# Experts of a mixture: which of two matrix products is split into fp32r passes

## What was changed

Gate and up are computed from fp32r parts in three passes each: ScalarE copies the raw matrix to a high part (two buffers), and VectorE writes the low part over the raw matrix in its set. x is split the same way. Down is one plain f32 product from the raw matrix, and its input is copied once. The splits of expert e + 1 are made during expert e.

```diff
+    at_lo = [Arena(nc, at) for at in sets_at]      # the places of the six raw sets
+    gate_lo = [at.put(f"e_gate_lo{i}", [P, KT, F], F32R) for i, at in enumerate(at_lo)]
+    up_lo = [at.put(f"e_up_lo{i}", [P, KT, F], F32R) for i, at in enumerate(at_lo)]
...
-                need(sp, down_ready, e - R + 1)
+                need(sp, down_done, e - R + 1)
                 load_down(sp, a, weights[u], e, down_loaded[u])
...
             def down(e):
                 pe.wait_ge(ht_ready, e + 1)
-                pe.wait_ge(down_ready, e + 1)
+                need(pe, down_loaded[e % R], 32 * loads_of(e))
                 need(pe, y_ready, e - 1)
-                product3(pe, m.bank[YB[b]][:, :],
-                         [(ht_hi[b][0:r, k, :], ht_lo[b][0:r, k, :], down_hi[b][0:r, k, :], down_lo[b][0:r, k, :])
-                          for k, r in enumerate(rows)]).then_inc(down_done, 1)
+                for k, r in enumerate(rows):
+                    last = pe.matmul(m.bank[YB[e % 2]][:, :], ht[e % 2][0:r, k, :], w_down[e % R][0:r, k, :],
+                                     start=(k == 0), stop=(k == GF - 1))
+                last.then_inc(down_done, 1)
+            def project(e, w_hi, w_lo, bank, done):
+                product3(pe, bank[:, 0:F], [(xt_hi[e % 2][:, k, :], xt_lo[e % 2][:, k, :], w_hi[:, k, :], w_lo[:, k, :])
+                                            for k in range(KT)]).then_inc(done, 1)
...
-                need(pe, gu_loaded[e % R], 32 * loads_of(e))
                 need(pe, hidden_ready, e - 1)
-                for w, bank, done in ((w_gate, GATEB, gate_done), (w_up, UPB, up_done)):
-                    for k in range(KT):
-                        last = pe.matmul(m.bank[bank[e % 2]][:, 0:F], xt[e % 2][:, k, :], w[e % R][:, k, :],
-                                         start=(k == 0), stop=(k == KT - 1))
-                    last.then_inc(done, 1)
+                pe.wait_ge(gate_lo_ready, e + 1)
+                project(e, gate_hi[e % 2], gate_lo[e % R], m.bank[GATEB[e % 2]], gate_done)
+                pe.wait_ge(up_lo_ready, e + 1)
+                project(e, up_hi[e % 2], up_lo[e % R], m.bank[UPB[e % 2]], up_done)
... ScalarE (gate_to_hi, up_to_hi: need gu_loaded of e, then one ACT.Copy of 128 x 1408)
+            gate_to_hi(0)
+            up_to_hi(0)
+            x_to_hi(0)
             for e in range(E):
+                if e + 1 < E:
+                    x_to_hi(e + 1)
+                    gate_to_hi(e + 1)
                 act.wait_ge(gate_done, e + 1)
                 need(act, hidden_ready, e - 1)
                 act.activation(silu[e % 2][:, :], m.bank[GATEB[e % 2]][:, 0:F], ACT.Silu).then_inc(silu_ready, 1)
-                for p, k in TILES:
-                    last = act.activation(down_hi[e % 2][p, k, :], w_down[e % R][p, k, :], ACT.Copy)
-                last.then_inc(down_hi_ready, 1)
+                if e + 1 < E:
+                    up_to_hi(e + 1)
                 if e >= 1:
                     weigh(e - 1)
...
-                    last = act.activation(ht_hi[e % 2][p, k, :], turned_hidden[p, k, :], ACT.Copy)
-                last.then_inc(ht_hi_ready, 1)
+                    last = act.activation(ht[e % 2][p, k, :], turned_hidden[p, k, :], ACT.Copy)
+                last.then_inc(ht_ready, 1)
... VectorE (x_to_lo, gate_to_lo, up_to_lo: one subtraction each, after the high part)
             for e in range(E):
                 if e + 1 < E:
-                    copy_x(e + 1)
+                    x_to_lo(e + 1)
                 if e + AHEAD < E:
                     copy_row_in(e + AHEAD)
                 copy_row_out(e)
+                if e + 1 < E:
+                    gate_to_lo(e + 1)
                 dve.wait_ge(silu_ready, e + 1)
                 dve.wait_ge(up_done, e + 1)
                 need(dve, h_turned, e - 1)
                 dve.tensor_tensor(hidden[e % 2][:, :], silu[e % 2][:, :], m.bank[UPB[e % 2]][:, 0:F],
                                   ALU.mult).then_inc(hidden_ready, 1)
-                ... the subtractions that made down_lo and ht_lo
+                if e + 1 < E:
+                    up_to_lo(e + 1)
```

More of the change, by code:

```diff
@@ L1938, in experts_phase @@
     w_gate, w_up, w_down = zip(*weights)
+    sets_at = [m.stage_at, m.after_slots, m.after_slots + WEIGHT_SET, m.rows_at] + [
+        m.after_slots + (2 + i) * WEIGHT_SET for i in range(R - PREFETCHED)]
+    at_lo = [Arena(nc, at) for at in sets_at]
+    gate_lo = [at.put(f"e_gate_lo{i}", [P, KT, F], F32R) for i, at in enumerate(at_lo)]
+    up_lo = [at.put(f"e_up_lo{i}", [P, KT, F], F32R) for i, at in enumerate(at_lo)]
     row_in = [stage_rest.put(f"row_in{i}", [P, 1], U32) for i in range(AHEAD)]
@@ L1942, in experts_phase @@
     xg = [(stage_rest if i < 3 else rows_rest if i < 6 else arena).put(f"xg{i}", [P, XS], F32) for i in range(AHEAD)]
-    xt = [arena.put(f"xgt{i}", [P, KT, P], F32) for i in range(2)]
+    xt_hi = [arena.put(f"xgt_hi{i}", [P, KT, P], F32R) for i in range(2)]
+    xt_lo = [arena.put(f"xgt_lo{i}", [P, KT, P], F32R) for i in range(2)]
     silu = [arena.put(f"e_silu{i}", [P, F], F32) for i in range(2)]
     hidden = [arena.put(f"e_hidden{i}", [P, F], F32) for i in range(2)]
[L1946 to L1949, removed]
+    ht = [arena.put(f"e_ht{i}", [P, GF, P], F32) for i in range(2)]
+    gate_hi = [arena.put(f"e_gate_hi{i}", [P, KT, F], F32R) for i in range(2)]
+    up_hi = [arena.put(f"e_up_hi{i}", [P, KT, F], F32R) for i in range(2)]
     TILES = ((slice(0, P), slice(0, GF - 1)), (slice(0, rows[GF - 1]), slice(GF - 1, GF)))
@@ L1960, in experts_phase @@
     gathered = [s(f"gathered{i}") for i in range(AHEAD)]
-    row_in_ready, row_out_ready, x_turned, xt_ready = s("row_in_ready"), s("row_out_ready"), s("e_x_turned"), s("e_xt_ready")
+    row_in_ready, row_out_ready, x_turned = s("row_in_ready"), s("row_out_ready"), s("e_x_turned")
+    xt_hi_ready, xt_ready = s("e_xt_hi_ready"), s("e_xt_ready")
     gate_done, up_done, silu_ready, hidden_ready = s("e_gate_done"), s("e_up_done"), s("e_silu_ready"), s("e_hidden_ready")
-    down_hi_ready, down_ready, ht_hi_ready = s("e_down_hi_ready"), s("e_down_ready"), s("e_ht_hi_ready")
+    gate_hi_ready, gate_lo_ready = s("e_gate_hi_ready"), s("e_gate_lo_ready")
+    up_hi_ready, up_lo_ready = s("e_up_hi_ready"), s("e_up_lo_ready")
     h_turned, ht_ready, down_done, y_ready = s("e_h_turned"), s("e_ht_ready"), s("e_down_done"), s("e_y_ready")
@@ L2018, in down @@
                 pe.wait_ge(ht_ready, e + 1)
-                pe.wait_ge(down_ready, e + 1)
+                need(pe, down_loaded[e % R], 32 * loads_of(e))
                 need(pe, y_ready, e - 1)
-                b = e % 2
-                product3(pe, m.bank[YB[b]][:, :],
-                         [(ht_hi[b][0:r, k, :], ht_lo[b][0:r, k, :], down_hi[b][0:r, k, :], down_lo[b][0:r, k, :])
-                          for k, r in enumerate(rows)]).then_inc(down_done, 1)
+                for k, r in enumerate(rows):
[5 more added lines that the diff above has]
+                                            for k in range(KT)]).then_inc(done, 1)
             turn_x(0)
@@ L2054, in weigh, with x_to_hi, gate_to_hi, up_to_hi @@
                                scale=xg[e % AHEAD][:, D + e:D + e + 1]).then_inc(y_ready, 1)
+            def x_to_hi(e):
+                act.wait_ge(x_turned, e + 1)
+                need(act, up_done, e - 1)
+                act.activation(xt_hi[e % 2][:, :, :], m.bank[XB][:, :].rearrange("p (k n) -> p k n", k=KT),
+                               ACT.Copy).then_inc(xt_hi_ready, 1)
+            def gate_to_hi(e):
+                need(act, gu_loaded[e % R], 32 * loads_of(e))
+                need(act, gate_done, e - 1)
+                act.activation(gate_hi[e % 2][:, :, :], w_gate[e % R][:, :, :], ACT.Copy).then_inc(gate_hi_ready, 1)
+            def up_to_hi(e):
+                need(act, gu_loaded[e % R], 32 * loads_of(e))
+                need(act, up_done, e - 1)
+                act.activation(up_hi[e % 2][:, :, :], w_up[e % R][:, :, :], ACT.Copy).then_inc(up_hi_ready, 1)
+            gate_to_hi(0)
+            up_to_hi(0)
+            x_to_hi(0)
             for e in range(E):
+                if e + 1 < E:
+                    x_to_hi(e + 1)
+                    gate_to_hi(e + 1)
                 act.wait_ge(gate_done, e + 1)
@@ L2059, in _ @@
                 act.activation(silu[e % 2][:, :], m.bank[GATEB[e % 2]][:, 0:F], ACT.Silu).then_inc(silu_ready, 1)
-                need(act, down_loaded[e % R], 32 * loads_of(e))
-                need(act, down_done, e - 1)
-                for p, k in TILES:
-                    last = act.activation(down_hi[e % 2][p, k, :], w_down[e % R][p, k, :], ACT.Copy)
-                last.then_inc(down_hi_ready, 1)
+                if e + 1 < E:
+                    up_to_hi(e + 1)
                 if e >= 1:
@@ L2067, in _ @@
                 act.wait_ge(h_turned, e + 1)
+                need(act, down_done, e - 1)
```

(24 more changed lines are left out.)

## What the kernel has to compute

```python
g = silu(einsum('ech,ehf->ecf', buf, w_gate))     # buf: the tokens of each expert
u = einsum('ech,ehf->ecf', buf, w_up)
d = einsum('ecf,efh->ech', g * u, w_down)
# each token adds topk_w * d of its experts to its row
```

## The kernel as it stood

| what | before |
|---|---|
| device time, median of 3 | 1811.92 us |
| span of the profiled execution (its own device time is not listed) | 1799.4 us |
| TensorE busy over the span | 1662.0 us (92%) |
| expert stage, 1600 to 1700 us of the span: TensorE, VectorE, ScalarE busy | 100.0, 46.8, 40.3 us |
| same stretch: DMA share, rate, granted clock | 1.03, 352 GB/s, 1.00 |
| plain f32 gate and up products, each | 459 ns x512 each matrix |
| the low part of w_down, VectorE; the high part, ScalarE | 950 ns, 832 ns, x128 each |
| scatter-add: issue on GpSimd; DMA to landing | median 1577 ns; 2.0/6.2/9.0 us min/median/max |
| TensorE busy 1772 to 1782; 1782 to 1792 | 8.47; 0.62 us |

### One profiled run, no edit

The page is one execution under the profiler, slowest core; times in us unless marked ns, Lnnn a source line. Parts: engine busy times, 40 slices in busy tenths (PEclk is TensorE's granted clock), DMA queues, the critical chain, the costliest instruction groups (busy, mean ns, idle before and its releaser), DMA issues. The chain is left out here.

```text
span 1799.4 us, 22628 instructions
## 1 busy us (share of the span) xinstructions
PE 1662.0 (92%) x7201; PEld 1177.9 (65%) x7201; DVE 1103.2 (61%) x2382; ACT 703.2 (39%) x1330; POOL 587.6 (33%) x859
## 2 busy tenths in 40 slices
PE   6997899999989899999967999999699999999995
PEld 5886454555547677777755767677477777777774
DVE  5444766666736778787878567797544444444442
ACT  3211455555552455555442142212044334433442
POOL 3001333433551334444445051121133333333322
PEclk9998799999999999999988999999899999999998
DMA  7344456556623500000010031102799999999994
GB/s 253 115 141 134 139 159 156 160 161 162 164 70 108 188 1 1 1 1 1 1 59 33 0 119 51 47 21 72 254 325 354 338 357 351 345 345 350 353 354 91
DMA packets 120679, 284.83 MB, mean 158 GB/s; under 512 B 23472, under 2 KB 35248, under 8 KB 120304
## 3 DMA queue, kind: packets, MB, share of 16 engines
q1 hardware_dynamic: 106224, 247.71, 40.0%
q0 software_dynamic: 14336, 35.66, 9.0%
HBM read 224.03 MB, written 54.69 MB: 155 GB/s over the span
## 5 line engine op out<-in xcount | busy, mean ns | idle before, releaser
L897 ACT ACTIVATE probs<-bank 128x512 f32<-128x512 f32 (+3 forms) x384 | 167.6, 503 | 185.4 <-PE bank L840 183.9
L2000 POOL DMA_INDIRECT out_x<-e_y,row_out x64 | 104.0, 1626 | 316.4 <-DMA out_x<-e_y,row_out 174.1
L2035 PE MATMUL bank<-w_gate,xgt 128*128 128x352 f32 x512 | 163.7, 463 | 0.0
L2035 PE MATMUL bank<-w_up,xgt 128*128 128x352 f32 x512 | 161.9, 459 | 0.0
L2101 DVE TENSOR_TENSOR e_hidden<-e_silu,bank 128x352 f32<-128x352 f32 x64 | 33.4, 522 | 201.4 <-issue 181.6
L815 PE MATMUL bank<-k_stack,q_stack 96*128 96x512 f32 (+2 forms) x360 | 136.2, 391 | 22.2 <-DMA k_stack<-qk_parts 11.8
L1200 PE MATMUL bank<-ln_xt_hi,gu_codes 128*128 128x512 f32 x352 | 145.6, 414 | 10.8 <-DVE gate_sum L1273 5.3
L854 PE MATMUL bank<-probs,v_ones 128*64 128x512 f32 (+3 forms) x768 | 142.1, 506 | 6.7 <-POOL probs L764 6.7
L940 DVE CUSTOM_DVE_ANT_0 masked_scores<-bank,wide_mask 128x128 bf16<-128x128 f32 (+1 forms) x240 | 109.3, 482 | 63.5 <-PE bank L815 62.8
L840 PE MATMUL bank<-q_stack,k_stack 98*128 98x512 f32 (+3 forms) x384 | 141.0, 382 | 2.1 <-ACT probs L897 1.8
L764 POOL TENSOR_SCALAR_AFFINE_SELECT probs<-probs 128x128 f32<-128x128 f32 x256 | 77.9, 321 | 196.5 <-ACT probs L897 192.4
(11 more groups left out here) (261 smaller groups left out, 3842.2 us busy)
## 6 DMA issues: line engine op xcount, KB each, us to landing
w_gate<-in_w_gate SPq DMA_DIRECT2D x64, 704.0 KB, 6.7
w_up<-in_w_up SPq DMA_DIRECT2D x64, 704.0 KB, 7.8
w_down<-in_w_down SPq DMA_DIRECT2D x64, 512.0 KB, 8.7
q_stack<-qk_parts SPq DMA_DIRECT2D x96, 128.0 KB, 3.8
k_stack<-qk_parts SPq DMA_DIRECT2D x96, 128.0 KB, 4.0
w_down<-in_w_down SPq DMA_DIRECT2D x64, 192.0 KB, 10.0
qk_parts<-qk_stage_hi SPq DMA_DIRECT2D x32, 256.0 KB, 2.0
qk_parts<-qk_stage_lo SPq DMA_DIRECT2D x32, 256.0 KB, 2.3
```

The lines of the kernel that those rows point to most:

```text
L897: act.activation(probs[u % PROBS][:, 0:cols], m.bank[EXPB[u % 3]][:, 0:cols], ACT.Exp, scale=scale).then_inc(exp_ready, 1)
L2000: pool.indirect_dma_start(out=a["out"][:, :], out_offset=bass.IndirectOffsetOnAxis(ap=row_out[e % YS][:, :], axis=0), in_=y[e % YS][:, :], ...
L2035: last = pe.matmul(m.bank[bank[e % 2]][:, 0:F], xt[e % 2][:, k, :], w[e % R][:, k, :], start=(k == 0), stop=(k == KT - 1))
```

## Expected

The prediction took the serial chain of scatter-adds, 7.80 us each, not TensorE, as the bound; with the first add perhaps 1 us earlier and a microsecond around the last two adds, 1811.9 - 2 = 1810 us, range 1798 to 1824.

## Timing with the edit

Slower: a run takes 0.77% more time than it did.

| what | before | after |
|---|---|---|
| device time, median | 1813.38 us (4 runs, 1809.47 to 1818.39) | 1826.33 us (4 runs, 1820.73 to 1832.23) |
| ratio, 95% interval | | 1.0077, 1.0044 to 1.011 |
| span of the profiled execution (after: its device time 1820.73) | 1799.4 us | 1819.0 us |
| first to last scatter-add issued | 481.9 us | 494.9 us |
| adds 0 to 57, mean distance | 7.80 us | 8.03 us |

The account below looks back on a forecast made before the run.

Parts of the forecast that it names:

- TensorE's gain: Expert stage, TensorE: faster gate and up, slower down; period 7.63 to 7.35 us, 18 us over 64 experts if TensorE set the end.
- The end is set by the chain of adds, not by TensorE: Scatter-adds into out_x run one after another, 7.80 us each over 57 intervals, slower than TensorE, so they set the end.
- TensorE would use up the lead of its weights and then stall: Expert stage: each add releases the weights six experts on, so a faster TensorE runs ahead, uses up that lead and stalls.
- The first add about 1 us earlier: Start of the expert stage: perhaps 1 us gained, shorter products against the extra splits of the first rows.
- After the last weight load the adds are 5.6 to 7 us apart whatever TensorE does: End of the expert stage: adds after the last load keep distances of 5.6 to 7 us, independent of TensorE.
- The distance of the adds: Chain of scatter-adds: 7.80 us apart; ScalarE (about 5.2 us per expert) and VectorE (4.8) stay under 7.8.
- 7.8 us as 1.57 of issue and 6.2 of landing: Each scatter-add into out_x: 1.57 us issue and 6.2 us median landing make 7.8 us per add.
- The strongest way to slower: Late load or split delays TensorE, longer VectorE copies slow GpSimd's issue 0.2 us; chain 8.0 per expert, 1825 us; slower 0.24.

## Afterwards

### Why the prediction was wrong

The main cause of the measured 0.77% is this: the change gave VectorE a long subtraction with both inputs in SBUF directly behind the copy of row_out, the row numbers of an add, and that copy waits for an earlier scatter-add to land. The same landing starts GpSimd's next add 0.8 us later, when the subtraction has begun, and the add's issue (GpSimd's work to start the transfer) then takes 2.34 us instead of 1.57. The adds run one after another and set the end of the kernel; between the first and the last they take 494.9 us instead of 481.9.

- **TensorE's gain.** It was said that the period of an expert falls from 7.63 to 7.35 us. It fell to 7.21 while TensorE had weights in hand. Right, and slightly too small: a pass of 352 columns costs 0.16 us, not 0.165. The six instructions of down take the 2.58 us that were forecast.
- **The end is set by the chain of adds, not by TensorE.** Right. In both kernels every add from the fifth on begins 0.78 to 0.83 us after a landing (one in each at 1.65), with its result long ready. With two of the three passes of gate and up left out, 16 of 24, the kernel still took 1.0068 of the time before, beside 1.0077 with all of them.
- **TensorE would use up the lead of its weights and then stall.** Right: from 1600 to 1700 it was busy 100.0 us before and 90.8 after.
- **The first add about 1 us earlier.** It came 0.6 us earlier, counted from the last store of the stage ahead.
- **After the last weight load the adds are 5.6 to 7 us apart whatever TensorE does.** Right in the sum: the last six distances are 37.1 us together before and 37.3 after, though single ones lie outside (5.47 and 8.05 after).
- **The distance of the adds.** This is the step that failed. The sum kept the 7.80 us between adds of the kernel before, the issue's 1.57 us in it, and counted the new ScalarE and VectorE work only against the 7.8 us of a round (5.2 and 4.8 us, "under 7.8"), as if work that fits in the round could harm nothing. So a longer issue stood in the sum at nothing. The amount of VectorE's work is indeed harmless: one more subtraction of 1.61 us an expert in the kernel before, with VectorE free of the landings, left the time at 0.999. Its place is not. The mean issue went from 1.63 to 2.12 us and the adds from 7.80 to 8.03 us apart, 57 times 0.23 = 13 us.
- **7.8 us as 1.57 of issue and 6.2 of landing.** The 7.80 was measured, but these two parts give it by luck. The landing is counted from the start of the issue, so it holds the issue already, and the 6.2 is a median over the adds and 17 plain stores to the same tensor. The adds alone take 6.5 us from issue to landing in the median, 6.8 in the mean, and 0.8 us more pass until the next issue.
- **The strongest way to slower.** It was named, with a chance of 0.24 for slower: a late load or split delays TensorE, longer VectorE copies slow GpSimd's issue by 0.2 us, the chain goes at 8.0 per expert, giving 1825 us. Measured were 8.03 and 1826.33. That it came so near is in part luck: TensorE's delay had no share in it, the mean issue grew by 0.5 us and not 0.2, and the transfers took back more than half of that. What was missed is that both engines wait for one event. With four buffers of row_out and adds slower than TensorE, VectorE comes to wait for landings from about the 20th expert on, each landing starts both engines, and the meeting comes nearly every round: it waited 120.4 us in 41 rounds, against 0.9 us in 2 before.

The direction is shown from several sides. Moving the 128x1 copy of row_out, with its wait, behind the subtractions brought the changed kernel from 1.0077 to 1.0029; eight buffers for it in place of four, 1.0034. (The intervals of both overlap slightly with that of the changed kernel.) The clearest pair is in the kernel before: an extra subtraction of 1.61 us together with a copy of row_out that waits one add closer cost 1.2%, wherever the subtraction stood, and the same subtraction with eight buffers, so that nothing ties VectorE to the landings, cost nothing (0.999). The closer wait without the extra subtraction was not run, so what each of the two adds to the 1.2% is open.

The delays total 135.9 - 104.0 = 31.9 us, and the chain grew by 13.0. Nearly all of the rest came back in the transfers: from the end of an issue to its landing the adds took 307.0 us in all, where they had taken 324.8. That queued transfers go on draining while GpSimd is held up would explain it, but no run separates this. Also open is the last 0.3% of the two repaired kernels. 30 and 24 of their 64 issues are still delayed, which may be all of it; but the kernel before with the extra subtraction and eight buffers has 19 delayed and no loss that its interval shows, and neither more ScalarE work alone nor a kernel without any delayed issue was run.

### What to carry to other kernels

Where a serial chain sets the end, list every engine that waits for the same event as the chain's next link, and look at what each does in the microsecond after it: work that fits in the round by its amount can still stand in the way by its place. Give small index buffers more copies than the ring of data they serve, so that the engine that fills them never waits for the chain: eight of them took one kernel here from 1.0119 to 0.999. Making an engine faster that already runs ahead of the chain can move waits onto its neighbours and put their work in step with the chain. Here TensorE gained 0.4 us an expert while it had weights in hand, and the kernel lost 0.77%.

### What the runs showed of the hardware

- The issue of a scatter-add, an indirect DMA of 128 rows, takes GpSimd 1.57 us. If a VectorE subtraction with both inputs in SBUF has begun before it and still runs, it lasts until 1.45 us after that instruction's end (2.34 us in the changed kernel, 2.42 in the kernel before with the extra subtraction and the closer wait). In the traces of all eight kernels 290 issues met one that had begun at least 0.07 us ahead, and each ended within 0.04 us of this rule, or of 1.57 us after its start where that is later. One that begins 0.09 us or more after the issue's start never lengthened it: with the subtraction for up beginning 0.41 us into it the issue took 1.59 us. Between 0.05 us ahead and 0.07 us behind it went either way: one that began 0.06 us behind gave the longest issue of all, 3.13 us, and one 0.04 us ahead left it at 1.57.
- A VectorE instruction with an input in PSUM doesn't hold the issue up: with row_out copied late in the changed kernel, the low part of x began 0.20 us before the issue at 1594.66 us and ended 0.49 us into it, and the issue took 1.59 us. The Trainium skill, in "SBUF — State Buffer", under "Who interferes with whom", says that a VectorE instruction with at most one SBUF input, outside its 2-port modes, doesn't contend with GpSimd; the trace agrees with this 1.59 us.
- With gate and up cut to one pass, TensorE stood idle 25.3 us of the 100 from 1500 to 1600, and its granted clock went back and forth between its two levels, 2.4 and 1.2 GHz, for a mean of 0.83. In the changed kernel the mean from 1600 to 1700 was 0.98, in the kernel before 1.00.
